# Entry of the first attention: its first input turned among the last down products, smaller clears, one weight conversion moved to the end of the block

### What is the reference?

```python
h = _L0_tok_ref(x, W, b, pos_embed)            # patches @ W + b + positions
h = h + _L0_attn_ref(_layernorm(h))            # softmax(x x^T / 16) x, across the batch
h = h + _L0_ffn_ref(_layernorm(h), W_in, b_in, W_out)   # tree-gated silu layer, width 2040
h = h + _L1_attn_ref(_layernorm(h), Wqkv, Wproj, bproj) # 16 heads of 16, rope, causal
h = h + _L1_ffn_ref(_layernorm(h), ...)        # 16/4 heads of 64, rope, causal; then 8 experts
```

```python
masked = acts * dmap                  # acts = silu(x @ W_in.T + b_in)
out = masked.reshape(B, WIDTH) @ W_out.T
...
qkv = (x @ Wqkv.T).reshape(B, T, 3, H, hd).transpose(2, 0, 3, 1, 4)
q = q * cos + _rotate_half(q) * sin
k = k * cos + _rotate_half(k) * sin
scores = where(causal, einsum('bhqd,bhkd->bhqk', q, k) * scale, -inf)
y = einsum('bhqk,bhkd->bhqd', softmax(scores), v)
```

### What was edited?

- TensorE turns the first input of the attention after the down product of chunk 12 of the last block, once the banks 0 and 1 have been read, instead of after all down products. VectorE makes its low part (`x_low(0)`) before it adds the last down products to the rows.
- GpSimd cleared `k_spread`, `p_att` and `v_spread` whole, after the rows had been added. Now VectorE clears only the pad columns of `k_spread` and `p_att`, and GpSimd clears `v_spread` whole, both after the last up product. The pads of the two input tiles are cleared before the tree-gated layer.
- Statistics and normalization of the rows of block 3 go behind the two ropes of block 0 (the normalization behind `spread_k(0)` too); GpSimd's power step goes behind its ropes.
- ScalarE converts the second weights at the end of `body(0)`, behind the eviction of the values of block 1, instead of behind the exponentials of block 0.

```diff
@@ -397,7 +397,7 @@
                                           "hi_ready", "lo_ready", "down_ps", "h_ready")}
         AT = {n: sem(f"att_{n}") for n in ("x2_ready", "x_ps", "xhi_ready", "x_ready", "proj_ps", "t_ready", "qk_pool", "kx_ready",
                                            "qx_ready", "v_ps", "v_ready", "s_ps", "st_ready", "sub_ready", "e_ready", "ri_ready",
-                                           "p_ready", "pt_ready", "y_ps", "y_ready", "o_ps", "h_ready", "zero_ready")}
+                                           "p_ready", "pt_ready", "y_ps", "y_ready", "o_ps", "h_ready", "zero_ready", "pad_ready")}
         MO = {n: sem(f"moe_{n}") for n in ("sq_ready", "rstd_ready", "r_ready", "xf_ready", "turn_ps", "turned", "lg_ps", "lg_ready",
                                           "diff_ready", "oh_ready",
                                           "cum_ps", "ohm_ready", "ex_ready", "rank_ps", "slot_ready", "a_ready",
@@ -597,7 +597,8 @@
                                             ALU.subtract).then_inc(FB["lo_ready"], 1)
                     if i > 0 and c == 9:
                         rstd_c(i - 1)
-            rstd_c(NBLK - 1)
+            pool.wait_ge(FB["l_ps"], NBLK * NCH)
+            nc.gpsimd.memset(vC, 0.0).then_inc(AT["zero_ready"], 1)
 
             def rstd_e(m):
 
@@ -632,12 +633,9 @@
                 nc.gpsimd.tensor_tensor(pC[:, n, :, 0:NPATCH], pC[:, n, :, 0:NPATCH], bc(riC[:, n, :], 2, NPATCH),
                                         ALU.mult).then_inc(AT["p_ready"], 1)
 
-            pool.wait_ge(FB["h_ready"], NBLK)
-            nc.gpsimd.memset(kC, 0.0)
-            nc.gpsimd.memset(pC, 0.0)
-            nc.gpsimd.memset(vC, 0.0).then_inc(AT["zero_ready"], 1)
             for p in range(pairs(0)):
                 rope(0, p)
+            rstd_c(NBLK - 1)
             for i in range(2 * NBLK):
                 if 0 < i <= NBLK:
                     rstd_e(i - 1)
@@ -802,7 +800,22 @@
                     ins = v.tensor_scalar(xnR[:, 3 * m + t, :], hR[:, 3 * m + t, :], mv[:, t, 0:1], rs[:, t:t + 1], ALU.subtract, ALU.mult)
                 ins.then_inc(LN[kind]["xn_ready"], 1)
 
+            def x_low(i):
+                dve.wait_ge(AT["xhi_ready"], i + 1)
+                at_least(dve, AT["v_ps"], i)
+                x_ps = ps[:, 0:2, 0:BLK].rearrange("p c (b n) -> p c b n", n=NPATCH)
+                low, high = (x[:, :, :, 0:NPATCH] for x in (xC_lo, xC_hi))
+                if i < NBLK:
+                    v.tensor_tensor(low, x_ps, high.bitcast(F32), ALU.subtract).then_inc(AT["x_ready"], 1)
+                else:
+                    for c in range(KC):
+                        ins = v.scalar_tensor_tensor(low[:, c], x_ps[:, c], vecs[:, 16 + c:17 + c], high[:, c].bitcast(F32),
+                                                     ALU.mult, ALU.subtract)
+                    ins.then_inc(AT["x_ready"], 1)
+
             dve.wait_ge(h_in, 64)
+            for x in (xC_hi, xC_lo):
+                v.memset(x[:, :, :, NPATCH:].bitcast(F32), 0.0)
 
             def feed(i):
                 for c in range(NCH):
@@ -837,27 +850,16 @@
                     if i == 1 and c == 13:
                         dve.wait_ge(w1_hi_ready, 1)
                         v.tensor_tensor(w1q_lo[:], w1q_raw[:], w1q_hi[:].bitcast(F32), ALU.subtract).then_inc(w1_lo_ready, 1)
+                if i == NBLK - 1:
+                    dve.wait_ge(FB["l_ps"], NBLK * NCH)
+                    v.memset(kC.rearrange("p h (b n) -> p h b n", n=32)[:, :, :, NPATCH:], 0.0)
+                    v.memset(pC[:, :, :, NPATCH:], 0.0).then_inc(AT["pad_ready"], 1)
+                    x_low(0)
                 dve.wait_ge(FB["down_ps"], (i + 1) * NCH)
                 v.tensor_tensor(hR[:, moved(i), :], hR[:, moved(i), :], flat(4), ALU.add).then_inc(FB["h_ready"], 1)
 
             for i in range(NBLK):
                 feed(i)
-
-            dve.wait_ge(FB["h_ready"], NBLK)
-            stats_rows("C", NBLK - 1, mvL)
-
-            def x_low(i):
-                dve.wait_ge(AT["xhi_ready"], i + 1)
-                at_least(dve, AT["v_ps"], i)
-                x_ps = ps[:, 0:2, 0:BLK].rearrange("p c (b n) -> p c b n", n=NPATCH)
-                low, high = (x[:, :, :, 0:NPATCH] for x in (xC_lo, xC_hi))
-                if i < NBLK:
-                    v.tensor_tensor(low, x_ps, high.bitcast(F32), ALU.subtract).then_inc(AT["x_ready"], 1)
-                else:
-                    for c in range(KC):
-                        ins = v.scalar_tensor_tensor(low[:, c], x_ps[:, c], vecs[:, 16 + c:17 + c], high[:, c].bitcast(F32),
-                                                     ALU.mult, ALU.subtract)
-                    ins.then_inc(AT["x_ready"], 1)
 
             def rope(i, p):
 
@@ -941,14 +943,12 @@
                 v.tensor_tensor(base[:, moved(m), :], base[:, moved(m), :], flat(0), ALU.add).then_inc(AT["h_ready"], 1)
 
             def attention():
-                for x in (xC_hi, xC_lo):
-                    v.memset(x[:, :, :, NPATCH:].bitcast(F32), 0.0)
-                x_low(0)
-                normal_rows("C", NBLK - 1, mvL, rsL)
                 for p in range(pairs(0)):
                     rope(0, p)
-                dve.wait_ge(AT["zero_ready"], 1)
+                dve.wait_ge(FB["h_ready"], NBLK)
+                stats_rows("C", NBLK - 1, mvL)
                 spread_k(0)
+                normal_rows("C", NBLK - 1, mvL, rsL)
                 for i in range(2 * NBLK):
                     body(i, i < 2 * NBLK - 1)
 
@@ -1257,9 +1257,6 @@
                         x_high(i + 1)
                     if n == 1 and i > NBLK:
                         moe_square(i - NBLK - 1)
-                if i == 0:
-                    act.wait_ge(w2_in, 32)
-                    a_.activation(w2q_hi[:], w2q_raw[:], ACT.Copy).then_inc(w2_hi_ready, 1)
                 if i + 1 < NBLK:
                     spread_q(i + 1)
                 if not nxt:
@@ -1274,6 +1271,9 @@
                     values(i + 1)
                 else:
                     exp_route(0)
+                if i == 0:
+                    act.wait_ge(w2_in, 32)
+                    a_.activation(w2q_hi[:], w2q_raw[:], ACT.Copy).then_inc(w2_hi_ready, 1)
 
             def attention():
                 x_high(0)
@@ -1420,6 +1420,19 @@
             pe.wait_ge(wff_lo_ready, 2 * PIECES)
             pe.wait_ge(xT_lo_ready, NTILE)
 
+            def turn_x(i):
+
+                if i < NBLK:
+                    pe.wait_ge(LN["C"]["xn_ready"], i + 1)
+                else:
+                    pe.wait_ge(AT["x2_ready"], i - NBLK + 1)
+                at_least(pe, AT["h_ready"], i - 1)
+                for t in range(3):
+                    src = xnR[:, 3 * i + t, :] if i < NBLK else x2R[:, t, :]
+                    for c in range(KC):
+                        ins = tr(ps[:, c, t * P:(t + 1) * P], src[:, c * P:(c + 1) * P], ident)
+                ins.then_inc(AT["x_ps"], 1)
+
             def feed(i):
                 LAG = 4
                 cols = slice(i * BLK, (i + 1) * BLK)
@@ -1447,22 +1460,12 @@
                         down(c - LAG)
                 for c in range(NCH - LAG, NCH):
                     down(c)
+                    if i == NBLK - 1 and c == NCH - LAG:
+                        pe.wait_ge(FB["a_ready"], NBLK * NCH - 2)
+                        turn_x(0)
 
             for i in range(NBLK):
                 feed(i)
-
-            def turn_x(i):
-
-                if i < NBLK:
-                    pe.wait_ge(LN["C"]["xn_ready"], i + 1)
-                else:
-                    pe.wait_ge(AT["x2_ready"], i - NBLK + 1)
-                at_least(pe, AT["h_ready"], i - 1)
-                for t in range(3):
-                    src = xnR[:, 3 * i + t, :] if i < NBLK else x2R[:, t, :]
-                    for c in range(KC):
-                        ins = tr(ps[:, c, t * P:(t + 1) * P], src[:, c * P:(c + 1) * P], ident)
-                ins.then_inc(AT["x_ps"], 1)
 
             xs = (xC_hi, xC_lo)
 
@@ -1566,7 +1569,8 @@
                 pe.wait_ge(w1_in, 48)
                 pe.wait_ge(w1_lo_ready, 1)
                 pe.wait_ge(bias_ready, 1)
-                turn_x(0)
+                pe.wait_ge(FB["a_ready"], NBLK * NCH)
+                pe.wait_ge(AT["pad_ready"], 1)
                 for p in range(pairs(0)):
                     project(0, p)
                 values(0)
```

### What does the profiler show before the change?

One profiled execution on the slowest core, in us unless ns is written; L12 is line 12 of the kernel. 1 busy time (PEld: TensorE's weight loads), 2 busy tenths in 40 slices (PEclk: granted clock), 3 DMA queues, 4 the chain that ended last, 5 costly groups with the idle time before them and its releaser, 6 DMA issues.

```text
span 774.7 us, 11612 instructions
## 1 busy us (share of the span) xinstructions
PE 645.9 (83%) x4427; PEld 614.7 (79%) x4427; DVE 485.1 (63%) x1018; ACT 328.2 (42%) x709; POOL 282.9 (37%) x335
## 2 busy tenths in 40 slices
PE   4999865999999958498998889999797724899994
PEld 3998844999999958487887778889797624899994
DVE  5677653657657487348969492955818450677773
ACT  4455432536353415456470605234042212767561
POOL 0115442637463671213407271240602061034444
PEclk9999986999999979799999999999997955999998
DMA  7354318900000000200000000000120038244731
GB/s 270 102 171 131 108 30 267 210 1 1 1 1 1 1 0 1 82 1 1 24 33 1 1 0 1 1 1 1 41 96 1 1 122 288 93 170 166 252 100 62
DMA packets 30661, 54.91 MB, mean 71 GB/s; under 512 B 5680, under 2 KB 22832, under 8 KB 29328
## 3 DMA queue, kind: packets, MB, share of 16 engines
q1 hardware_dynamic: 28224, 46.71, 19.3%
q0 software_dynamic: 2384, 7.49, 2.6%
HBM read 38.43 MB, written 15.77 MB: 70 GB/s over the span
## 4 chain that ended last, share of the span: by engine, by line
PE 58%; DVE 21%; issue 5%; POOL 5%; ACT 5%; DMA 3%; SPq 1%; ACTq 0%; POOLq 0%
PE ps L1362 12%; PE ps L1363 11%; PE ps L1364 11%; PE ps L1522 8%; PE ps L1556 7%; DVE t_rope L872 5%; PE ps L1506 3%; DVE s_att L888 2%; DVE work_a L751 1%; DVE soft_small L891 1%; DVE soft_small L896 1%; DVE xn_rows L802 1%; POOL wff_lo L566 1%; PE ps L1590 1%; DMA x_raw<-in_x 1%
## 5 line engine op out<-in xcount | busy, mean ns | idle before, releaser
L596 POOL TENSOR_TENSOR a_lo<-work_b,a_hi 128x384 fp32r<-128x384 f32 x64 | 70.8, 1113 | 74.7 <-ACT a_hi L1173 74.6
L1522 PE MATMUL ps<-s_att,v_spread 128*128 128x96 f32 x512 | 64.1, 289 | 12.9 <-issue 10.4
L1522 PEld LDWEIGHTS ps<-s_att,v_spread 128*128 128x128 f32 x512 | 63.1, 205 | 13.5 <-issue 13.5
L1362 PE MATMUL ps<-wtok_hi,xa_hi 128*128 128x256 f32 x192 | 59.6, 310 | 10.9 <-DVE xa_lo L708 8.6
L1180 ACT ACTIVATE work_b<-ps,vecs 128x384 f32<-128x384 f32 x64 | 37.2, 582 | 68.8 <-DVE work_b L825 27.9
L1506 PEld LDWEIGHTS ps<-q_att,k_spread 128*128 128x128 f32 x512 | 62.3, 192 | 1.3
L1506 PE MATMUL ps<-q_att,k_spread 128*128 128x96 f32 x512 | 61.5, 273 | 0.0
L831 DVE TENSOR_TENSOR work_b<-work_b 128x384 f32<-128x384 f32 x60 | 38.3, 639 | 31.9 <-ACT work_b L1180 31.9
L1362 PE MATMUL ps<-wff_hi,a_hi 128*128 128x256 f32 x192 | 54.4, 283 | 2.8 <-POOL a_lo L596 2.8
L1364 PE MATMUL ps<-wtok_hi,xa_lo 128*128 128x256 f32 x192 | 54.7, 285 | 0.0
L1363 PE MATMUL ps<-wtok_lo,xa_hi 128*128 128x256 f32 x192 | 54.6, 285 | 0.0
(11 more groups left out here) (244 smaller groups left out, 1896.8 us busy)
## 6 DMA issues: line engine op xcount, KB each, us to landing
xs<-zero_row SPq DMA_DIRECT2D x2, 3072.0 KB, 24.2
x_raw<-in_x SPq DMA_DIRECT2D x11, 512.0 KB, 3.8
w_even<-in_wexp SPq DMA_DIRECT2D x4, 1024.0 KB, 6.5
w_even<-in_wexp SPq DMA_DIRECT2D x8, 512.0 KB, 5.4
w_odd<-in_wexp SPq DMA_DIRECT2D x4, 1024.0 KB, 6.6
rest_rows<-xs SPq DMA_DIRECT2D x8, 387.0 KB, 3.5
xs_rows<-xs SPq DMA_DIRECT2D x8, 384.0 KB, 4.2
wtok_raw<-in_wtok SPq DMA_DIRECT2D x4, 512.0 KB, 5.8
```

The source lines that it names most:

```text
L596: nc.gpsimd.tensor_tensor(al[:, c % 4, :], accB[:, c % 4, :], ah[:, c % 4, :].bitcast(F32), ALU.subtract).then_inc(FB["lo_ready"], 1)
L1362: mm(dst, w[0], x[0], start=first, stop=False, skip_group_check=mixed)
L1522: ins = mm(ps[:, 4 + 2 * n + hp, b * 96:(b + 1) * 96], vC[:, 4 * q + b, hp * P:(hp + 1) * P], src, start=True, stop=True)
```

### How fast was the old version?

| what | value |
|---|---|
| time, median of 3 runs (lowest to highest) | 776.76 us (776.35 to 777.83) |
| time of the profiled execution | 776.54 us |
| its span in the trace | 774.7 us |
| busy in the span: TensorE, VectorE, ScalarE, GpSimd | 83%, 63%, 42%, 37% |

### Faster or slower?

Change in run time: -2.9%.

The kernel takes 754.66 us (median of 4 runs, 754.34 to 755.12) against 777.3 us of the kernel before (4 runs), a ratio of 0.9708 with a 95% interval of 0.9691 to 0.9725: 22.6 us faster. The forecast was 753.5 us. The span of the profiled execution went from 774.7 to 753.2 us, 21.5 us less, and the granted clock over it from 0.932 to 0.944.

What follows compares the result with a forecast made beforehand. The prediction took two TensorE holes, where the chain of waits leaves it, as the bound: 776.8 - 10 (entry) - 13.7 (block 0) + 0.5 (conversion's new place) = 753.6 us. It forecast 753.5 us, range 750.5 to 758.5.

Steps and rivals of the forecast that it cites:

- Both of its mechanisms: Two TensorE holes that the chain of waits leaves: the entry, 10 us off, and block 0, 13.7 us off.
- The hole in block 0: TensorE in block 0: ScalarE's 11.7 us wait for second weights delays evictions; 10.4 and 3.3 us go, 13.7 us.
- the conversion's new place: Ahead of block 1's first exponential: most of the 2.8 us conversion fits in ScalarE's gap, 0.5 us charged.
- The first rope starts 10 us earlier: Attention entry: projections start when TensorE is free, about 271.2 us; rope near 273.5 instead of 283.7, 10 us earlier.
- Why the clears cost time: Entry: GpSimd's clears hold up VectorE's row normalizations, one of 8.7 us against a 0.4 us median, ahead of the first rope.
- GpSimd's remaining clear may cost 1 to 2 us: Entry: the 3.5 us clear, if it holds up pad clears and the input's low part, loses 1 to 2 us.
- The gain at the rope passes on whole: From first rope onward: the sum takes the entry's 10 us off the kernel time in full.
- Later stretches only move: Later blocks and the experts' part: should only move earlier, with no term of their own in the sum.
- The way to a slower end: Remaining clear delays last sum and ropes as before, ScalarE's wait reappears whole in block 1: 779.6 us; slower: chance 0.02.

### Why was the prediction right?

The forecast was 753.5 us, in a range of 750.5 to 758.5; the measured time is 754.66 us. Both of its mechanisms are in the runs, and part of the close hit is luck. The main cause of the gain is that ScalarE no longer stands waiting for the second weights in front of work that TensorE needs: that part alone is worth 13.5 of the 22.6 us. The forecast's reasons, one by one.

**The hole in block 0 was ScalarE's wait for the second weights, and it goes: right.** ScalarE stood 11.7 us in front of a conversion of 2.8 us while the evictions of the weighted values stood behind it. With the conversion moved behind the eviction of block 1's values, and nothing else changed, the kernel took 764.01 us against 777.47: 13.5 of the 22.6 us. The forecast had 13.7, less 0.5 for the conversion's new place. Measured from an instruction that all kernels share just ahead of the entry (the last gated activation of the tree-gated layer, "the common instruction" below), the output product of block 0 came 14.0 us earlier and the end 13.5 us. The price of the new place was put too high: the conversion now stands in the chain of waits ahead of block 1's first exponential, but it costs 0.12 us. With it alone moved, the gain is 13.98 us at block 0's output product and 13.86 at the weighted values of block 1; in the full change the two are 23.36 and 23.24 us.

**The first rope starts 10 us earlier: right, 10.25 us** (from 17.76 to 7.51 us behind the common instruction). The way there was right too: TensorE takes up the projections with no idle, and 2.28 us later the rope starts, where the forecast had 2.3. The share of each part was not forecast, and the runs give it, one execution each. The clears alone brought the rope forward by 4.9 us. The new order of VectorE's and GpSimd's work, together with the clears, brought 7.1 us, and turning the input early the last 3.2 us, 1.1 of them because the projections then ran at full clock throughout.

**Why the clears cost time: half right.** The forecast said that GpSimd's 8.7 us of clears held VectorE's normalization up, and so the rope. They do: one normalization took 8.7 us while they ran, against a median of 0.4, and 1.05 us for all three once they were gone or it stood behind them. But with the normalization alone moved out of the way, the rope came 5.2 us earlier and the kernel gained only 2.1 us (775.37). GpSimd's own rope sums stood behind the same clears in its queue. The clears held the entry on two engines, and freeing one passed on 2.1 of the rope's 5.2 us. The sum was right all the same, because the change frees both.

The page "SBUF — State Buffer" of the Trainium skill says in "Who interferes with whom" that a VectorE `tensor_scalar` can enter a mode that contends with GpSimd for a shared port, and that the loser is blocked for the whole instruction, while an instruction of VectorE with at most one input in SBUF, outside those modes, doesn't contend. The traces agree on both, except that the hold was longer than one instruction: the normalization was held for 8.7 us, through three clears in a row. With it moved, the rope products, which read PSUM and one table, ran their usual 4.03 us for eight in the middle of the clears.

**GpSimd's remaining clear may cost 1 to 2 us: it cost nothing.** VectorE's pad clears came first (268.30 and 269.27 us), GpSimd's started at 269.96, and the input's low part took its usual 0.96 us under it and was done at 271.57 us, 1.2 us before TensorE was free for it at 272.81.

**The gain at the rope passes on whole: wrong by 0.85 us.** Of the 10.25 us at the rope, 9.4 reach the weighted values of block 0. Before, the values' products stood right ahead of the scores, because they waited for the rope, and TensorE was idle for 1.32 us in between; each group of 16 score matmuls took 1.92 us at the full clock. After, the values are done at 280.2 us, TensorE is idle for 3.75 us, and the first two groups take 3.57 and 2.45 us, a granted clock of 0.50, the 1.2 GHz level, for the first of them. The first exponential, behind ScalarE's eviction of the values, still came 10.2 us sooner; the loss falls behind it: the slow scores, the turned input, the other scores and the projections of block 1 stand in one chain on TensorE ahead of the next rope. How much of it is the clock is not shown by a run of its own. In the execution with the conversion alone moved, milder slow scores (2.86 and 2.45 us) cost nothing at the weighted values.

**Later stretches only move: right.** The gain is 23.24 us at the weighted values of block 1 and 23.24 at the end. In between it dips to 22.63 us at the weighted values of block 4, since the execution before had the scores of that block at full clock and the one after had not (the granted clock of the stretch is 1.00 and 0.96). The other experiments have the slow scores there too, so the execution before is the exception.

**The exact sum is luck in part.** Measured in the traces it is 10.25 - 0.85 + 13.96 - 0.12 = 23.24 us; the forecast had 10 + 13.7 - 0.5 = 23.2. The loss of 0.85 us, which it had at nothing, was made up by a rope and a hole that gave 0.25 and 0.26 us more and a conversion that cost 0.38 us less than it said.

**What the span lacks lies ahead of the change's main part.** From the common instruction on, the span is 23.2 us shorter; the span of the profiled executions as a whole is 21.5 us shorter, since that instruction came 1.74 us later. Of these, 0.54 us belong to the change: the pads of the two input tiles are cleared right behind the wait for the rows, in the chain.

```profile
123.66 6.69 DMA h_rows<-h_rows_d
130.35 0.11 issue
130.46 0.27 DVE x_hi_att L818
130.73 0.27 DVE x_lo_att L818
131.02 0.63 DVE work_b L827
```

The rest, about 1.2 us, is already there at the start of the first stage (VectorE's first statistics start at 21.63 us and not at 20.40), ahead of anything that was changed. It is scatter between executions: of the three kernels that leave that part alone, two differ from the kernel before by 1.0 and 1.1 us at the common instruction and one by 0.1. The kernel after with the input turned late has the pads in the same place but starts its first statistics at 20.42 us, and it is only 0.44 us behind at the common instruction.

**The way to a slower end**, in which the wait reappears in block 1 and the remaining clear holds VectorE, did not happen: the second weights have landed before ScalarE comes to them, since DMA moves next to nothing from 311.8 us on and the conversion starts at 317.94.

```profile
303.30:311.80 8.50, 7.37 (x65) 7.24 (x65) 5.85 (x15) 6.12 (x22) 3.18 (x4) 1.00 0.45 173
311.80:333.70 21.90, 20.15 (x137) 17.98 (x137) 16.08 (x34) 13.37 (x26) 6.74 (x11) 1.00 0.00 1
```

### What carries over to other kernels?

An engine with a queue in order should come to a load's consumer only when the load has landed; if work that others wait for stands behind it, moving the consumer by one step is worth the whole wait, here 13.5 us for three lines. When one engine's long clear seems to hold another engine up, look at what stands behind the clear in its own queue too: both have to be freed, and a run that frees one alone shows what each is worth. Cut such clears to the pads, and put them where both engines are idle; the two small clears here would fit into VectorE's 8.39 us of idle ahead of the rows' landing, for the 0.54 us that they cost behind it (this was not tried).

### What did the runs show of the hardware?

- One VectorE `tensor_scalar` of 128 x 256 elements took 8.73 us (median 0.405) beside three GpSimd memsets in a row (3.51, 1.82 and 3.51 us). It started at 274.31 us, 0.13 us behind the first memset, and ended at 283.04, 0.15 us behind the last: the joints between the memsets did not let it in.
- VectorE's rope products, with one input in PSUM and one in SBUF, took 4.03 us for eight in the middle of GpSimd's clears, and 4.03 us for eight in the kernel after, where no clear ran beside them.
- The clock fell at a place where the work in front had become faster: behind an idle time of 1.32 us the first 16 score matmuls ran at full speed (1.92 us), behind 1.76 us they took 2.86, and behind 3.75 to 6.11 us, in four kernels, 3.57. The first two are the same code. There the values' products in front ran at the lower level to their end in the one (0.41 us each) and came back to full speed for the last four in the other (0.28 us each), and the projections further ahead had 0.53 and 0.34 us. So the clock in one execution of a kernel does not tell the clock in the next, and how much the idle time and the work in front each count for is not separated here.
